# Score banks as a ring of three read in halves, exponent banks as a ring of four, and weight magnitudes over TensorE

### What does this kernel compute?

```python
xn = layernorm(x)
q, k, v = split(xn @ qkvw + qkvb)                # 32 heads of 16
probs = softmax(q @ k.T / sqrt(16))              # 1024 x 1024 for each batch and head
attn = (probs @ v) @ ow + ob
h = silu(xn @ w_gate) * (xn @ w_up)              # 512 -> 1376, weights dequantised from 4 bits
out = x + attn + h @ w_down
```

### What was edited?

psM becomes three banks of 512 columns, used in turn by the halves of all score tiles; each half is released by itself. Of every three tiles, two are read as two reduces of 512 columns, whose results a minimum (the maxima are kept negated) joins once for each unit of 16 tiles; the third, whose halves lie side by side in banks 1 and 2, is read by one reduce of 1024. psE becomes four banks.

In the first stage the reduce across partitions goes from GpSimd to a transpose on TensorE, a reduce on VectorE and a second transpose; the scaling of the k and v weights goes from GpSimd into the rounding on ScalarE; x comes in four loads; the rows of ones in ka come by DMA; TensorE runs 128 products whose results aren't used; the first chunk takes its projections in pairs. The feed-forward part is as it was.

```diff
-RING = 3
+RING = 4
+MB3 = 3
...
+def halves_read(g):
+
+    return g // 6 * 5 + (1, 2, 3, 4, 5, 5)[g % 6]
...
 def max_scores(nc, pe, t, n0, g0, r, halves=range(S // BANK)):
...
-    if 0 in halves and n0 + r >= 2:
-        pe.wait_ge(t["max_done"], n0 + r - 1)
...
     for h in halves:
-        ins = nc.tensor.matmul(t["psM"][:, r % 2, h * BANK:(h + 1) * BANK], qa[row:row + SPLIT, par, pair, q0:q0 + P],
-                               ka[row:row + SPLIT, par, pair, h * BANK:(h + 1) * BANK], start=True, stop=True)
-        if h == S // BANK - 1:
-            ins.then_inc(t["scores_ready"], 1)
+        g = 2 * (n0 + r) + h
+        if g >= MB3:
+            pe.wait_ge(t["max_done"], halves_read(g - MB3))
+        nc.tensor.matmul(t["psM"][:, g % MB3], qa[row:row + SPLIT, par, pair, q0:q0 + P],
+                         ka[row:row + SPLIT, par, pair, h * BANK:(h + 1) * BANK], start=True, stop=True).then_inc(t["scores_ready"], 1)
...
 def maximum(nc, v, t, n0, r):
 
-    v.wait_ge(t["scores_ready"], n0 + r + 1)
-    nc.vector.tensor_reduce(t["negmax"][:, (r // PASS) % 2, r % PASS:r % PASS + 1], t["psM"][:, r % 2], axis=AX.X, op=ALU.max,
-                            negate=True).then_inc(t["max_done"], 1)
+    n, col = n0 + r, r % PASS
+    m, g = t["negmax"][:, (r // PASS) % 2], 2 * (n0 + r)
+    if n % 3 == 2:
+        v.wait_ge(t["scores_ready"], g + 2)
+        nc.vector.tensor_reduce(m[:, col:col + 1], t["psM"][:, 1:3], axis=AX.XY, op=ALU.max, negate=True).then_inc(t["max_done"], 1)
+    else:
+        for h in range(2):
+            v.wait_ge(t["scores_ready"], g + h + 1)
+            to = m[:, col:col + 1] if h == 0 else t["negsecond"][:, n // PASS % 3, col:col + 1]
+            nc.vector.tensor_reduce(to, t["psM"][:, (g + h) % MB3], axis=AX.X, op=ALU.max, negate=True).then_inc(t["max_done"], 1)
...
 def split_max(nc, v, t, u, j):
...
-    v.wait_ge(t["max_done"], (u + 1) * PASS)
+    v.wait_ge(t["max_done"], halves_read(2 * (u + 1) * PASS - 1))
+    nc.vector.tensor_tensor(m, m, t["negsecond"][:, u % 3], ALU.min).then_inc(t["split_step"], 1)
+    v.wait_ge(t["split_step"], 2 * u + 1)
...
-            def all_reduce(a, b, known):
-                pool.wait_ge(max_ready, known)
-                nc.gpsimd.partition_all_reduce(bigall[:, a:b], big[:, a:b], P, bass.bass_isa.ReduceOp.max).then_inc(max_all, 1)
-
-            def w_scale(i):
-                cols = slice(i * H, (i + 1) * H)
-                to16 = SC[("wq_to16", "wk_to16", "wv_to16")[i]]
-                for k in range(KT):
-                    nc.gpsimd.tensor_scalar(w32[:, k, cols], w32[:, k, cols], sc[:, to16:to16 + 1], 0.0, ALU.mult, ALU.add).then_inc(w_scaled, 1)
...
+            def largest(g):
+                (a, b), n = RANGES[g], RANGES[g][1] - RANGES[g][0]
+                v.wait_ge(max_turned, g + 1)
+                step(nc.vector.tensor_reduce(top[0:n, g:g + 1], turned[0:n, g], axis=AX.X, op=ALU.max))
+                nc.vector.tensor_scalar(tops[0:n, g], ident[0:n, :], 0.0, top[0:n, g:g + 1], ALU.mult, ALU.add).then_inc(tops_ready, 1)
...
+            def idle_products(n):
+                for i in range(n):
+                    nc.tensor.matmul(psP[:, 0, 0:P], t["identb"][:, :], t["identb"][:, :], start=True, stop=True)
...
+            def turn_max(g):
+                (a, b), n = RANGES[g], RANGES[g][1] - RANGES[g][0]
+                pe.wait_ge(max_ready, KNOWN[g])
+                nc.tensor.transpose(turned[0:n, g], big[:, a:b], ident[:, :]).then_inc(max_turned, 1)
+
+            def spread_max(g):
+                n = RANGES[g][1] - RANGES[g][0]
+                pe.wait_ge(tops_ready, g + 1)
+                nc.tensor.transpose(spread[:, g, 0:n], tops[0:n, g], ident[0:n, 0:n]).then_inc(max_all, 1)
...
-            t["psM"] = heads.enter_context(nc.psum_tensor("psM", [P, 2, S], FP32))
+            t["psM"] = heads.enter_context(nc.psum_tensor("psM", [P, MB3, BANK], FP32))
```

More of the change, by code:

```diff
@@ L108, in max_scores @@
     for h in halves:
-        ins = nc.tensor.matmul(t["psM"][:, r % 2, h * BANK:(h + 1) * BANK], qa[row:row + SPLIT, par, pair, q0:q0 + P],
-                               ka[row:row + SPLIT, par, pair, h * BANK:(h + 1) * BANK], start=True, stop=True)
-        if h == S // BANK - 1:
-            ins.then_inc(t["scores_ready"], 1)
-def maximum(nc, v, t, n0, r):
-    v.wait_ge(t["scores_ready"], n0 + r + 1)
-    nc.vector.tensor_reduce(t["negmax"][:, (r // PASS) % 2, r % PASS:r % PASS + 1], t["psM"][:, r % 2], axis=AX.X, op=ALU.max,
-                            negate=True).then_inc(t["max_done"], 1)
+        g = 2 * (n0 + r) + h
[3 more added lines that the diff above has]
+                         ka[row:row + SPLIT, par, pair, h * BANK:(h + 1) * BANK], start=True, stop=True).then_inc(t["scores_ready"], 1)
+def maximum(nc, v, t, n0, r):
+    n, col = n0 + r, r % PASS
[8 more added lines that the diff above has]
+            nc.vector.tensor_reduce(to, t["psM"][:, (g + h) % MB3], axis=AX.X, op=ALU.max, negate=True).then_inc(t["max_done"], 1)
 def split_max(nc, v, t, u, j):
     m, p = t["negmax"][:, j % 2], t["mparts"][:, j % 2]
-    v.wait_ge(t["max_done"], (u + 1) * PASS)
+    v.wait_ge(t["max_done"], halves_read(2 * (u + 1) * PASS - 1))
+    nc.vector.tensor_tensor(m, m, t["negsecond"][:, u % 3], ALU.min).then_inc(t["split_step"], 1)
+    v.wait_ge(t["split_step"], 2 * u + 1)
     nc.vector.tensor_scalar(p[:, :, 0], m, 2.0 ** -MAX_EXP, None, ALU.mult).then_inc(t["split_step"], 1)
-    v.wait_ge(t["split_step"], u + 1)
+    v.wait_ge(t["split_step"], 2 * u + 2)
     nc.vector.scalar_tensor_tensor(p[:, :, 1], m, 2.0 ** -MAX_EXP, p[:, :, 0], ALU.mult, ALU.subtract).then_inc(t["mparts_ready"], 1)
@@ L185, in norm_and_qkv @@
         bigall = sb("bigall", [P, MAGS], FP32)
+        RANGES = ((MB, BQ), (MK, BK), (MV, BV), (MO, MAGS))
+        KNOWN = (2, 3, 6, 7)
+        ones = sb("ones", [MAXROWS, S], FP16)
+        top = sb("top", [MAGS, len(RANGES)], FP32)
+        tops = sb("tops", [MAGS, len(RANGES), P], FP32)
         expo = sb("expo", [P, MAGS], I32)
@@ L197, in norm_and_qkv, with x_turned @@
         idx = t["idx_raw"]
-        psT = t["psM"][:, 1].rearrange("p (b k n) -> p b k n", b=2, k=KT)
+        psX = ctx.enter_context(nc.psum_tensor("psX", [P, BANK], FP32))
+        psT = [bank.rearrange("p (k n) -> p k n", k=KT) for bank in (t["psM"][:, 2], psX[:, :])]
+        turned = t["psM"][:, 0].rearrange("p (g n) -> p g n", n=P)
+        spread = t["psM"][:, 1].rearrange("p (g n) -> p g n", n=P)
         psP = ctx.enter_context(nc.psum_tensor("psP", [P, 4, BANK], FP32))
+        def x_turned(c, i):
+            return psT[i % 2] if c > 0 or i < 2 else psP[:, i].rearrange("p (k n) -> p k n", k=KT)
         x_loaded = [sem(f"x_loaded{i}") for i in range(2)]
+        x_first = [sem(f"x_first{i}") for i in range(TPC)]
         w_loaded = [sem(f"w_loaded{i}") for i in range(3)]
@@ L209, in norm_and_qkv @@
         xhi_ready, xlo_ready = sem("xhi_ready"), sem("xlo_ready")
-        max_ready, max_all, w_scaled, wo_scaled, ones_ready = sem("max_ready"), sem("max_all"), sem("w_scaled"), sem("wo_scaled"), sem("ones_ready")
+        max_ready, max_turned, tops_ready, max_all = sem("max_ready"), sem("max_turned"), sem("tops_ready"), sem("max_all")
+        wo_scaled, ones_set, ones_ready = sem("wo_scaled"), sem("ones_set"), sem("ones_ready")
         scales_ready, whi_ready, wlo_ready, wohi_ready, wolo_ready = (sem(n) for n in (
@@ L225, in norm_and_qkv @@
         OUTS = QKM + TPC
+        WARM = 100
+        W_TO16 = [SC[name] for name in ("wq_to16", "wk_to16", "wv_to16")]
         @block.sync
@@ L232, in _ @@
                 sp.sem_inc(v_stored[s], 16)
-            sp.dma_start(xin[:, 0], x_tiles[:, 0:TPC, :]).then_inc(x_loaded[0], 16)
+            for i in range(TPC):
+                sp.dma_start(xin[:, 0, i], x_tiles[:, i, :]).then_inc(x_first[i], 16)
             for i in range(3):
@@ L263, in _ @@
                 sp.wait_ge(v_stored[s], 16 * (1 + first * TPC // 2))
-            sp.wait_ge(ones_ready, 2)
+            sp.wait_ge(ones_ready, 32)
             for c in range(first, CH):
@@ L278, in _ @@
             nc.gpsimd.memset(ident[:, :], 0.0).then_inc(iota_ready, 1)
+            nc.gpsimd.memset(ones[:, :], 2.0 ** MAX_EXP).then_inc(ones_set, 1)
             nc.gpsimd.iota(t["shift"][:, :], [[0, 1]], base=0, channel_multiplier=1).then_inc(iota_ready, 1)
@@ L287, in _ @@
             pool.dma_start(idx[0:FL, KT + FT - 1:KT + FT], gidx_d[(FT - 1) * P:INTER].rearrange("(p k) -> p k", k=1), allow_slow_non_contiguous=True).then_inc(idx_loaded, 16)
+            pool.wait_ge(ones_set, 1)
+            for side in range(2):
+                row = side * SIDE + SPLIT
+                pool.dma_start(t["ka"][row:row + MAXROWS].rearrange("p a v n -> p (a v) n"),
+                               ones[:, :].unsqueeze(1).broadcast_to([MAXROWS, 2 * PAIRS, S])).then_inc(ones_ready, 16)
             def qk_rest(c, m):
@@ L292, in qk_rest @@
```

(152 more changed lines are left out.)

### What did one profiled run look like?

How to read it: one execution, slowest core, us unless ns; L and a number is a source line. 1 busy time by engine, 2 the same in 40 slices (tenths; PEclk the granted TensorE clock), 3 DMA queues, 4 the chain that set the end, 5 groups by cost and what they waited for, 6 DMA issues and landing times. The chain is left out here.

```text
span 1234.6 us, 17703 instructions
## 1 busy us (share of the span) xinstructions
PE 1153.5 (93%) x6640; PEld 385.6 (31%) x6640; DVE 824.3 (67%) x976; ACT 736.0 (60%) x1384; POOL 246.3 (20%) x195
## 2 busy tenths in 40 slices
PE   4499997899999999999999999888999999999998
PEld 2144431222222222222222222113444444444443
DVE  6465477989999999999999999941421331331231
ACT  2434336988999989999999899895310320320220
POOL 1443241252222202312123122230700000000000
PEclk9899997999999999999999999999999999999999
DMA  7145523233140322313313114014220010020000
GB/s 250 43 120 147 130 76 96 62 92 108 53 139 19 121 62 61 111 47 90 93 45 112 53 53 134 16 44 163 76 77 26 0 68 34 0 68 34 0 0 34
DMA packets 63649, 91.16 MB, mean 74 GB/s; under 512 B 24880, under 2 KB 33360, under 8 KB 63584
## 3 DMA queue, kind: packets, MB, share of 16 engines
q1 hardware_dynamic: 55600, 64.57, 17.1%
q0 software_dynamic: 6176, 25.37, 6.8%
q10 hardware_dynamic: 1808, 0.35, 0.2%
HBM read 64.25 MB, written 25.75 MB: 73 GB/s over the span
## 5 line engine op out<-in xcount | busy, mean ns | idle before, releaser
L118 DVE TENSOR_REDUCE negmax<-psM 128x1 f32<-128x1024 f32 x512 | 602.8, 1219 | 32.8 <-PE psM L109 28.1
L785 ACT ACTIVATE probs<-psE 128x512 f32<-128x512 f32 x1024 | 529.0, 607 | 56.4 <-PE psE L891 56.3
L891 PE MATMUL psE<-qa,ka 50*128 50x512 f16 x1024 | 310.4, 386 | 20.4 <-ACT probs L785 14.2
L109 PE MATMUL psM<-ka,qa 48*128 48x512 f16 x1024 | 299.2, 385 | 21.5 <-DVE negmax L118 18.1
L903 PE MATMUL psV<-probs,va 128*17 128x512 f32 x2048 | 274.4, 603 | 0.0
L891 PEld LDWEIGHTS psE<-qa,ka 50*128 50x128 f16 x1024 | 76.2, 94 | 339.2 <-ACT probs L785 297.5
L1015 ACT ACTIVATE gated<-psG,sc 128x512 f32<-128x512 f32 (+1 forms) x44 | 30.2, 687 | 211.8 <-PE psU L1087 211.8
L1087 PE MATMUL psG<-xT,wgu 128*128 (+1 forms) x528 | 121.1, 379 | 1.8 <-DVEq L1029 1.8
L1087 PE MATMUL psU<-xT,wgu 128*128 (+1 forms) x528 | 121.1, 379 | 0.0
L1099 PE MATMUL psD<-wd,hT 128*128 128x512 f16 (+1 forms) x528 | 115.3, 379 | 0.0
L1036 DVE SCALAR_TENSOR_TENSOR h<-psU,sc,gated 128x512 f32<-128x512 f32 (+1 forms) x44 | 32.9, 748 | 113.1 <-ACT gated L1015 113.1
(11 more groups left out here) (101 smaller groups left out, 715.7 us busy)
## 6 DMA issues: line engine op xcount, KB each, us to landing
qk_dram<-parts SPq DMA_DIRECT2D x32, 256.0 KB, 2.1
sums_dram<-pv_out SPq DMA_DIRECT2D x32, 256.0 KB, 2.6
qa<-qk_dram SPq DMA_DIRECT2D x96, 64.0 KB, 2.3
ka<-qk_dram SPq DMA_DIRECT2D x96, 64.0 KB, 2.3
qw<-in_L_ffn_qweight_gu POOLq DMA_DIRECT2D x8, 688.0 KB, 5.5
v_dram<-vst SPq DMA_DIRECT2D x16, 272.0 KB, 3.5
va<-v_dram SPq DMA_DIRECT2D x16, 272.0 KB, 3.1
xin<-in_L_attn_x SPq DMA_DIRECT2D x4, 1024.0 KB, 9.8
```

Of the source, the lines that this page charges most:

```text
L109: ins = nc.tensor.matmul(t["psM"][:, r % 2, h * BANK:(h + 1) * BANK], qa[row:row + SPLIT, par, pair, q0:q0 + P], ka[row:row + SPLIT, par, ...
L118: nc.vector.tensor_reduce(t["negmax"][:, (r // PASS) % 2, r % PASS:r % PASS + 1], t["psM"][:, r % 2], axis=AX.X, op=ALU.max, negate=True). ...
L785: nc.scalar.activation(probs[:, k % 3, i], psE[:, exp_slot(k, i) % RING], ACT.Exp, scale=HD ** -0.5).then_inc(ring_free, 1)
L891: nc.tensor.matmul(psE[:, ring_slot(exp_slot(k, i))], ka[row:row + AUG, par, pair, s * P:(s + 1) * P], qa[row:row + AUG, par, pair, half * ...
```

### How fast was the old version?

| | |
|---|---|
| median of 3 runs | 1236.54 us (1231.09 to 1239.63) |
| the profiled execution: time, span | 1236.43 us, 1234.6 us |
| TensorE products busy | 1153.5 us, 93% |
| VectorE busy | 824.3 us, 67% |
| ScalarE busy | 736.0 us, 60% |
| GpSimd busy | 246.3 us, 20% |

### What did the forecast say?

The prediction took VectorE's own work on row maxima to set the pace in attention. Its terms, 36 + 6 + 5 - 10 - 17 = +20 us, gave 1256 us, range 1224 to 1284 us.

### Did it help?

The edit cost 6.3% of the run time.

The changed kernel takes 1312.59 us (median of 4 runs, 1310.29 to 1314.64) against 1234.32 us for the kernel before in the same comparison: ratio 1.0635, 95% interval 1.0608 to 1.0662, 78 us slower. The profiled execution spans 1312.5 us.

A forecast was written before the change was run, and what follows sets the result against it.

The forecast's parts named there:

- New waits from the shorter ring: Attention: with three score banks TensorE runs only one and a half tiles ahead instead of two; +5 us, a guess.
- the 10 us of idle time that the forecast gave back: Attention: part of VectorE's idle time ahead of its row maxima would go, -10 us.
- The last chunk of projections: Ahead of attention: the sum had no term for it; extra read starts ahead of attention were left out.
- Half reads: Attention, VectorE: 0.11 us for each of 341 extra read starts, less those ahead of attention; +36 us.
- the joining minimum: Attention, VectorE: an extra minimum for each of 32 units at 0.2 us; +6 us.
- The strongest way to the other side: Starts hide: attention grows only 7 us, 16 us VectorE idle and 20 us first stage go; 1208 us, no own chance.
- The first stage: Before attention: GpSimd work leaves, saving TensorE's 10.8 us wait and some 6 us of ScalarE's for scaled weights; -17 us.
- The fourth exponent bank: Attention, psE: it helps ScalarE, which doesn't set the pace; no term in the sum.

### Why was the prediction wrong?

The direction was right, the size was not: 1256 us (1224 to 1284) was forecast and 1312.59 us measured, +78 us instead of +20. The direction was partly luck: the forecast got its sign from the cost of the half reads, which turned out nearly nothing, and put at 5 us what made the whole loss. The main cause is the ring of three banks for the scores (psM). With two of three tiles read as halves but four banks in psM and three for the exponents (psE) the kernel took 1229.67 us; with psM cut to three banks and all else of attention kept, 1320.27 us. That is 90.6 us for one bank.

**New waits from the shorter ring, forecast at 5 us as a guess: the step that failed.** The forecast took the loss of half a tile of lead as small because VectorE set the pace. But the lead was what kept VectorE fed. It idled 10.4 us ahead of its reads in the 400 us from 300 to 700 before and 36.1 us after, so the 10 us of idle time that the forecast gave back grew instead; TensorE's idle time ahead of score products went from 9.4 to 78.6 us. VectorE's busy time rose as well, from 2.43 to 2.55 us a step, where the same reads with four banks took 2.48: a read that begins after a wait overlaps nothing.

The larger part comes from the wide read, the one in three that takes a tile's 1024 columns at once. It holds two of three banks until its end, so that TensorE can write only one half ahead of it. With that read split in two as well, ring and order kept, the kernel took 1264.56 us: 48 of the 78 us gone. TensorE's order may add to it: it takes its products in one order, so a wait for a bank also delays the exponent products and the psV products of 1.05 us. That is read from the timeline and not shown by a run. With the halves of the score tiles spread over TensorE's order the kernel took 1306.22 us, some 6 us less, and its waits behind the wide reads stayed (43.9 against 43.0 us in the 400 us).

With three banks and no wide read, 34.9 us remain above two of three tiles in halves with four banks. In attention VectorE sets the pace again there, busy 391.19 of 400 us, with more reads than in the kernel with four banks; how much of the remainder is these reads and how much the ring of three is not shown.

**The last chunk of projections wasn't in the sum.** It writes the first 26 score tiles through the same ring, two tiles at a time: four halves into three banks. It grew from 49.18 to 67.10 us, 17.9 us, and so gave back more than the 9.8 us that the first three chunks had gained. The forecast left the reads of these tiles out as lying ahead of attention, and named no wait there.

**Half reads, forecast at +36 us, and the joining minimum, +6.** With four banks all this came to 1.6 us by the medians (1229.67 against 1228.07 us with whole reads), within the noise. The forecast took 0.15 us for the start of a read, from reads of 2048 and 12 columns, and 0.11 us of it as not hidden, since busy time over count gave 1.18 us for a whole read of 1.22. That is no distance between reads in a row: it mixes reads that overlap the one before with reads that begin after a wait and overlap nothing. Without waits a read of 512 columns starts 0.60 us after the one before, one of 1024 columns 1.13 us, so an extra start costs about 2 x 0.60 - 1.13 = 0.07 us. And VectorE's idle time took most of that up: its work was 2.48 instead of 2.43 us a step (394.74 us for 159 steps with half reads and four banks, 388.26 us for 160 in the kernel before), the step 2.52 instead of 2.50 us. The Trainium skill, "Vector Engine (DVE) Microarchitecture Reference", section 5.2 Measured stream behaviour on trn2, gives for streams of 32-bit integers 1.0417 ns for a column and about 75 ns for an instruction after queue overlap. By an estimate from these figures 512 columns take 0.61 us and 1024 take 1.14 us, and the traces here agree, with 0.60 and 1.13 us between starts.

**The strongest way to the other side, 1208 us if a start hides behind the read before it, came half true.** A start does hide largely, 0.08 of some 0.15 us. But this way reckoned with no new waits, with 16 us of VectorE's idle time gone, and with 20 us from the first stage; even with four banks and nearly free half reads the kernel took 1229.67 us.

**The first stage, forecast at -17 us.** With the new first stage alone the kernel took 1228.07 against 1235.90 us, 7.8 us less, and the last chunk started 9.8 us earlier. The sign held, and the size was half. TensorE's wait of 10.8 us for GpSimd went, but two shorter ones came in its place ahead of the second chunk (1.65 us for a bank of psP, 1.02 us for the low part of the v weights); its wait for normalised rows went only from 3.42 to 2.70 us. And of ScalarE's waits for scaled weights, taken at 6 us, at most 2.5 us had reached TensorE's products.

**The fourth exponent bank, forecast as worth nothing.** It was worth 7.7 us by the medians beside the ring of three (1320.27 us with three, 1312.59 with four). The ratios' intervals overlap, so a small gain is likely and not shown firmly.

### What carries over to other kernels?

The engine that sets the pace can be starved by a shorter buffer although it makes the same reads: before a bank is taken from a ring, reckon how long its reader lasts on what is full when the writer, in its own order, is away longest, and compare that with both sides' idle time in the trace. A read that holds several slots of a ring until it ends makes the ring shorter still; here splitting it won 48 us, although it adds reads. Cost a small operation by the distance between starts in a run of them without waits, not by its length.

### What did the runs show of the hardware that was not expected?

Where VectorE's reads from psM follow without a wait, each overlaps the next by about 0.08 us at both lengths (0.68 us long and 0.60 apart; 1.21 long and 1.13 apart), so two halves cost 6% more than a whole, and not the 12% that their lengths give.

With psV products of a quarter of the columns, TensorE's granted clock stood at 0.50 to 0.57 from 300 to 900 us, near the lower of its two levels, 1.2 GHz, although its products were busy 174.94 of the 200 us from 300 to 500; in the changed kernel with whole psV products it was 1.00 there, with 160.95 us busy. A product of 512 columns for the scores took 609 ns instead of 383, and the kernel with work left out took 35 us more than the changed one, 1347.54 against 1312.59 us.
